# Patch embedding of later images as a further stream of the loop, with three images embedded ahead

**Trace summary.** How to read it: one execution, slowest core, us unless ns; L and a number is a source line. 1 busy time by engine, 2 the same in 40 slices (tenths; PEclk the granted TensorE clock), 3 DMA queues, 4 the chain that set the end, 5 groups by cost and what they waited for, 6 DMA issues and landing times.

```text
span 8444.3 us, 128971 instructions
## 1 busy us (share of the span) xinstructions
PE 7410.8 (88%) x44631; PEld 4512.5 (53%) x44631; DVE 5668.8 (67%) x10828; ACT 3950.7 (47%) x5076; POOL 1129.1 (13%) x951
## 2 busy tenths in 40 slices
PE   6995788899888888888998888888889989888887
PEld 6994455555555555455555555555445555555554
DVE  1004577767777777777777777777777777777777
ACT  0001255555454555555555444555555554544554
POOL 2222111101111111111110111111111010111111
PEclk9886699989998898889989998898899998998998
DMA  3331111111111111111111111111111111111111
GB/s 85 90 91 30 30 37 28 36 34 37 31 30 37 29 32 37 37 37 28 34 37 37 28 33 37 27 34 37 37 31 34 34 37 35 30 33 37 27 34 36
DMA packets 259665, 316.89 MB, mean 38 GB/s; under 512 B 32657, under 2 KB 246906, under 8 KB 258852
## 3 DMA queue, kind: packets, MB, share of 16 engines
q1 hardware_dynamic: 258852, 306.76, 15.2%
HBM read 193.24 MB, written 131.91 MB: 39 GB/s over the span
## 4 chain that ended last, share of the span: by engine, by line
PE 55%; DVE 19%; issue 8%; ACT 8%; POOL 1%; DVEq 0%; DMA 0%; ACTq 0%; SPq 0%; PEld 0%; POOLq 0%; PEldq 0%
PE PS L1739 17%; PE PS L1982 12%; PE PS L1748 8%; PE PS L1927 7%; ACT big L1236 4%; DVE smax L1667 3%; DVE decays L1327 3%; PE PS L1762 2%; PE PS L1836 2%; PE PS L1985 2%; DVE decays L1326 1%; DVE gated L1335 1%; DVE gated L1334 1%; PE PS L1866 1%; PE PS L1906 1%
## 5 line engine op out<-in xcount | busy, mean ns | idle before, releaser
L1667 DVE TENSOR_REDUCE smax<-PS 128x1 f32<-128x732 f32 (+1 forms) x2338 | 2110.4, 913 | 1082.9 <-PE PS L1985 876.4
L1236 ACT ACTIVATE big<-PS 128x732 f32<-128x732 f32 (+1 forms) x2304 | 1784.9, 778 | 2248.4 <-PE PS L1985 1464.3
L1982 PE MATMUL PS<-big 96*128 96x366 bf16 (+3 forms) x9284 | 2324.0, 349 | 533.0 <-DVE smax L1667 318.5
L1982 PEld LDWEIGHTS PS<-big 96*128 96x128 bf16 (+3 forms) x9284 | 869.3, 110 | 1818.3 <-DVE smax L1667 529.9
L1985 PE MATMUL PS<-negbig,identb 128*128 128x128 bf16 (+4 forms) x5416 | 1201.3, 223 | 0.0
L1927 PE MATMUL PS<-big,V 128*17 128x366 f32 (+1 forms) x9248 | 1056.5, 536 | 97.2 <-issue 72.2
L1985 PEld LDWEIGHTS PS<-negbig,identb 128*128 128x128 bf16 (+1 forms) x5416 | 590.8, 109 | 199.6 <-issue 64.6
L972 POOL TENSOR_SCALAR V<-Vn 128x384 f32<-128x384 f32 x98 | 95.2, 972 | 3904.6 <-ACT Vn L1139 3494.7
L1739 PE MATMUL PS<-xTE,w_in 96*128 96x366 f32 x1632 | 558.0, 489 | 24.2 <-DVE x L1361 11.2
L1739 PEld LDWEIGHTS PS<-xTE,w_in 96*128 96x128 f32 x1632 | 314.5, 198 | 229.0 <-issue 22.0
L1739 PE MATMUL PS<-xTY,w 96*128 96x366 f32 x1056 | 404.9, 507 | 8.5 <-ACT hotT L1154 8.5
(11 more groups left out here) (264 smaller groups left out, 10854.3 us busy)
## 6 DMA issues: line engine op xcount, KB each, us to landing
big<-scr_qk SPq DMA_DIRECT2D x1188, 91.5 KB, 3.3
scr_qk<-decays SPq DMA_DIRECT2D x132, 411.8 KB, 3.4
big<-in_x SPq DMA_DIRECT2D x34, 588.0 KB
scr_h<-hY SPq DMA_DIRECT2D x33, 576.0 KB, 2.8
hX<-scr_h SPq DMA_DIRECT2D x32, 576.0 KB, 3.7
scr_emb<-scr_tok SPq DMA_DIRECT2D x32, 546.8 KB
inner<-scr_emb SPq DMA_DIRECT2D x34, 480.0 KB
out<-hX SPq DMA_DIRECT2D x33, 480.0 KB
```

The source lines that it names most:

```text
L1236: a.activation(halves(PT[0:w, GH * (n % 2) + hh, :]), pv.wide(job, w), ACT.Exp).then_inc(pv.free(job), 1)
L1667: v.tensor_reduce(smax[0:w, hd, j:j + 1], pv.wide(job, w), AX.XY, ALU.max).then_inc(pv.free(job), 1)
L1982: ins = t.matmul(pv.slot(job)[0:w, c, 0:CW], lhsT=left[0:n_rows, 128 * j:128 * j + w], rhs=right[0:n_rows, c0:c0 + CW], start=True, stop=l ...
```

**Timings so far.**

| | us |
|---|---|
| median of 3 runs | 8436.73 |
| the profiled execution | 8446.32 |
| its span in the trace | 8444.3 |
| TensorE busy in the span | 7410.8 (88%) |
| VectorE busy | 5668.8 (67%) |
| ScalarE busy | 3950.7 (47%) |
| GpSimd busy | 1129.1 (13%) |
| mean clock granted to TensorE | 0.89 |

**Computes.**

```python
# the part that the change moves: x is (32, 3, 224, 224)
patches = lax.conv_general_dilated_patches(x, filter_shape=(16, 16), window_strides=(8, 8), ...)
tok = jnp.einsum('bnp,dp->bnd', patches, w) + b
out = jnp.concatenate([cls, tok], axis=1) + pos_embedding
...
# what the loop does with the tokens of an image
u = silu(conv(xn @ w_in));  h = R * S (scans over the tokens);  x = x + (y * silu(z)) @ w_out
x = x + ffn(x) (8 experts, one per token)
attn = softmax(q @ k.T * SCALE * (1 - temperature * eye));  x = x + (attn @ v) @ w_proj
x = x + tree_ffn(x)
```

**Change tried.** Only images 0 to 2 are embedded in the phase ahead. Each loop body i embeds image i + 3 (modulo 32, so the last three bodies embed images that are already done). The body's new jobs are: twelve transfers that bring the image in as strips of cells on 112 partitions, three sorting operations on GpSimd, 28 transposes in two PSUM jobs (fb1, fb2), two copies on ScalarE, the 36 products in three jobs (ft0 to ft2), three additions on VectorE, and the way out over scratch tensors. The pixels, the sorted cells and their transposes lie in the buffers of xTX and xTY, and the tokens in hX. The row of ones that xTX holds is written anew in each body. The beats in all tables are set anew; of these the diff shows only parts of Z_VECTOR, Y1_TENSOR and Y1_VECTOR (in Y2, for example, x2T goes from beat 0 to 1, x3T from 11 to 19, and the values v1 from 50 to 60; att0 goes from 5 to 13).

```diff
+NEAR = 3
+XQ = IMG // 4
...
-Z_VECTOR = [(0, "take"), (1, "heads_a"), (1, "heads_b"), (5, "att0"), (5, "att1"), (13, "ln4"), (37, "tree"),
-            (42, "coef"), (44, "out")]
...
-Y1_TENSOR = [(13, "xnT", ["xnT0", "xnT1"]), (15, "xz0", ["xz0"]), (19, "xz1", ["xz1"]), (31, "xz2", ["xz2"]),
-             (39, "proj", ["proj"]), (43, "dt0", ["dt0"]), (45, "dt1", ["dt1"]), (47, "dt2", ["dt2"]),
-             (48, "Cc", ["Cc"]), (48, "Bc", ["Bc"]), (56, "B15", ["B15"]), (61, "C15", ["C15"]),
-             (69, "tail", ["tail"]), (69, "mix0", ["mix0"]), (69, "mix1", ["mix1"])]
...
-Y1_VECTOR = [(3, "stats"), (11, "xn"), (16, "conv0_0"), (17, "conv0_1"), (19, "conv0_2"), (19, "conv0_3"),
-             (26, "conv1_0"), (27, "conv1_1"), (27, "conv1_2"), (30, "conv1_3"), (32, "conv2_0"), (34, "conv2_1"),
-             (36, "conv2_2"), (36, "conv2_3"), (43, "bd"), (45, "delta0"), (45, "cum0"), (46, "delta1"), (47, "cum1"),
-             (48, "delta2"), (48, "cum2"), (48, "g15a"), (50, "g15b"), (56, "e15a"), (57, "e15b"), (59, "e15s"),
-             (61, "e15c"), (63, "e15d"), (63, "main0a"), (64, "main0b"), (64, "main1a"), (64, "main1b"),
-             (65, "main2a"), (65, "main2b"), (67, "flag"), (69, "mix0"), (69, "mix1"), (71, "ln2")]
...
+Z_VECTOR = [(0, "take"), (2, "heads_a"), (2, "heads_b"), (13, "att0"), (13, "att1"), (14, "ln4"), (21, "tree"),
+            (23, "coef"), (42, "out")]
...
+Y1_TENSOR = [(21, "xnT", ["xnT0", "xnT1"]), (24, "xz0", ["xz0"]), (27, "xz1", ["xz1"]), (33, "xz2", ["xz2"]),
+             (43, "proj", ["proj"]), (55, "dt0", ["dt0"]), (55, "dt1", ["dt1"]), (57, "dt2", ["dt2"]),
+             (59, "Cc", ["Cc"]), (59, "Bc", ["Bc"]), (67, "B15", ["B15"]), (68, "C15", ["C15"]),
+             (72, "tail", ["tail"]), (72, "mix0", ["mix0"]), (72, "mix1", ["mix1"])]
...
+Y1_VECTOR = [(14, "stats"), (20, "xn"), (24, "conv0_0"), (26, "conv0_1"), (30, "conv0_2"), (30, "conv0_3"),
+             (33, "conv1_0"), (33, "conv1_1"), (34, "conv1_2"), (39, "conv1_3"), (40, "conv2_0"), (40, "conv2_1"),
+             (41, "conv2_2"), (41, "conv2_3"), (44, "bd"), (56, "delta0"), (56, "cum0"), (57, "delta1"), (57, "cum1"),
+             (58, "delta2"), (59, "cum2"), (60, "g15a"), (65, "g15b"), (67, "e15a"), (67, "e15b"), (67, "e15s"),
+             (68, "e15c"), (68, "e15d"), (69, "main0a"), (70, "main0b"), (70, "main1a"), (70, "main1b"),
+             (70, "main2a"), (70, "main2b"), (71, "flag"), (72, "mix0"), (72, "mix1"), (72, "ln2")]
...
+FRONT_TENSOR = [(68, "fb1", ["fb1"]), (69, "fb2", ["fb2"]), (71, "ft0", ["ft0"]), (71, "ft1", ["ft1"]),
+                (72, "ft2", ["ft2"])]
+FRONT_SCALAR = [(68, "fb1"), (69, "fb2")]
+FRONT_VECTOR = [(70, "ft0"), (70, "ft1"), (72, "ft2")]
...
-BODY = Places(merged_jobs(0, Z_TENSOR, Y2_TENSOR, VAL_TENSOR, Y1_TENSOR, GATE_TENSOR), [FIRST.turns[k] + LEADIN.turns[k] for k in range(SLOTS)])
+BODY = Places(merged_jobs(0, Z_TENSOR, Y2_TENSOR, VAL_TENSOR, Y1_TENSOR, GATE_TENSOR, FRONT_TENSOR), [FIRST.turns[k] + LEADIN.turns[k] for k in range(SLOTS)])
...
+        xTXY = sb("xTXY", [128, 4 * TW])
+        xTX = xTXY[0:KD + 1, 0:2 * TW].rearrange("p (m t) -> p m t", m=2)
+        xTY = xTXY[0:KD, 2 * TW:4 * TW].rearrange("p (m t) -> p m t", m=2)
+        w_tok = sb("w_tok", [128, FT, D])
+        w_tok1, w_tok2 = w_tok[:, 0:4, :], w_tok[:, 4:6, :]
+        px_raw = [xTXY[:, 8 * XQ * c:8 * XQ * c + 8 * w].rearrange("p (r w) -> p r w", w=w) for c, w in enumerate((XQ, XQ, XQ + 8))]
+        px_cell1 = xTXY[:, 4 * TW - 1408:4 * TW - 512].rearrange("p (x n) -> p x n", n=128)
+        px_cell2 = xTXY[:, 4 * TW - 512:4 * TW].rearrange("p (x n) -> p x n", n=64)
+        bl1 = xTXY[:, TW:TW + FLAT + 2]
+        bl2 = xTXY[:, TW + FLAT + 2:TW + 2 * FLAT + 2]
...
-                with sp.Fori(0, B // 2) as k:
-                    for p in range(2):
-                        sp.wait_ge(px_sorted, 2 * k + (p + 1))
-                        sp.sem_inc(waits_apart, 1)
-                        load((2 * k + (p + 2)) % B, p)
-                        sp.wait_ge(tok_moved[p], 16 * k + 16)
-                        sp.sem_inc(waits_apart, 1)
-                        sp.wait_ge(patch_taken, 6 * k + (3 * p + 6))
-                        store(p)
-                    for p in range(2):
-                        sp.wait_ge(tok_stored[p], 16 * k + 32)
-                        sp.sem_inc(waits_apart, 1)
-                        move(2 * k + p, p)
...
+                for n in range(NEAR):
+                    p, k = n % 2, n // 2
+                    if n + 2 < NEAR:
+                        sp.wait_ge(px_sorted, n + 1)
+                        load(n + 2)
+                    sp.wait_ge(patch_taken, 3 * n + 6)
+                    sp.dma_start(scr_tok[p].rearrange("(t p) d -> p t d", p=FP), toks[p][0:FP, :, :]).then_inc(tok_stored[p], 16)
+                    sp.wait_ge(tok_stored[p], 16 * k + 16)
+                    sp.dma_start(scr_emb[n, 2:T, :].rearrange("(y x) d -> x y d", x=OUT),
+                                 scr_tok[p].rearrange("(x y) d -> x y d", y=NY)[:, 0:OUT, :]).then_inc(first_moved[p], 16)
+                    sp.wait_ge(first_moved[p], 16 * k + 16)
+                sp.wait_ge(base_kept, 16)
...
+            def cells_of(n):
+
+                for xq in range(4):
+                    r0 = 64 * (xq // 2) + NY * (xq % 2)
+                    for c in range(C):
+                        w = XQ + (8 if c == 2 and xq < 3 else 0)
+                        sp.dma_start(px_raw[c][r0:r0 + NY, :, 0:w],
+                                     ap["x"][n, c].rearrange("(y r) w -> y r w", r=8)[:, :, XQ * xq:XQ * xq + w]) \
+                            .then_inc(cells_in, 16)
+
+            def tokens_out(i, image):
+
+                sp.wait_ge(free[BODY.slot["ft2"]], BODY.freed(i, "ft2"))
+                sp.sem_inc(waits_apart, 1)
+                sp.dma_start(scr_tok[2].rearrange("(t p) d -> p t d", p=FP), hX[0:FP, :, :]).then_inc(tok_out, 16)
+                sp.wait_ge(tok_out, at(i, "tok_out", 16))
+                sp.sem_inc(waits_apart, 1)
+                sp.dma_start(scr_emb[image, 2:T, :].rearrange("(y x) d -> x y d", x=OUT),
+                             scr_tok[2].rearrange("(x y) d -> x y d", y=NY)[:, 0:OUT, :]).then_inc(tok_moved, 16)
+
+            sp.sem_inc(tok_moved, 16)
...
+                sp.wait_ge(tok_moved, at(i, "tok_moved", 16))
+                sp.sem_inc(waits_apart, 1)
                 load_emb((i + 2) % B)
...
+                cells_of((i + NEAR) % B)
+                sp.wait_ge(out_stored, at(i, "out_stored", 32))
+                sp.sem_inc(waits_apart, 1)
+                sp.dma_start(hX[0:FP, :, :], scr_base.rearrange("(t p) d -> p t d", p=FP)).then_inc(base_in, 16)
                 shift_in_place(i, 2, BODY, i)
                 stacks_in(i + 1, 1, i)
                 shift_in_place(i + 1, 0, BODY, i)
-                sp.wait_ge(out_stored, at(i, "out_stored", 32))
-                sp.sem_inc(waits_apart, 1)
+                tokens_out(i, (i + NEAR) % B)
                 sp.dma_start(hX[:, :, :], scr_h[i]).then_inc(hx_in, 16)
                 stacks_in(i + 1, 2, i)
...
+                if i is not None:
+                    sort_cells(i, pv)
...
+            def sort_cells(i, pv):
+
+                for job in ("v1", "k1"):
+                    g.wait_ge(pv.free(job), pv.freed(job))
+                    g.sem_inc(waits_apart, 1)
+                g.wait_ge(cells_in, at(i, "cells_in", 192))
+                g.sem_inc(waits_apart, 1)
+                for c, (px, k) in enumerate(((px_cell1, 0), (px_cell1, 1), (px_cell2, 0))):
+                    x = 8 if c == 2 else 7
+                    ins = g.tensor_scalar(px[0:120, :, 64 * k:64 * k + 64].rearrange("p x (r s) -> p r x s", s=8),
+                                          px_raw[c][0:120].rearrange("p r (x s) -> p r x s", x=x), 1.0, 0.0, ALU.mult, ALU.add)
+                ins.then_inc(cells_sorted, 1)
+                g.wait_ge(cells_sorted, at(i, "cells_sorted", 1))
+                g.sem_inc(waits_apart, 1)
+                g.memset(xTX[KD:KD + 1, 0, :], 1.0).then_inc(row_of_ones, 1)
+                g.wait_ge(row_of_ones, at(i, "row_of_ones", AHEAD + 1))
+                g.sem_inc(waits_apart, 1)
+
+            g.sem_inc(row_of_ones, AHEAD)
...
+            def front_scalar(i, pv):
+
+                yield "fb1"
+                a.wait_ge(pv.full("fb1"), pv.filled("fb1"))
+                a.activation(bl1[:, 0:FLAT].rearrange("p (b n) -> p b n", b=2), pv.slot("fb1")[:, :, 0:FLAT // 2],
+                             ACT.Copy).then_inc(pv.free("fb1"), 1)
+                yield "fb2"
+                a.wait_ge(pv.full("fb2"), pv.filled("fb2"))
+                a.activation(bl2[:, 0:FLAT].rearrange("p (b n) -> p b n", b=2), pv.slot("fb2")[:, :, 0:FLAT // 2],
+                             ACT.Copy).then_inc(pv.free("fb2"), 1)
...
+            def front_vector(i, pv):
+
+                for q in range(3):
+                    job = f"ft{q}"
```

(161 more changed lines are left out.)

29 lines of the change are left out of this document (2 added, 27 removed), and 6 rows, old and new, of the table Y2_TENSOR.

**Estimate beforehand.** TensorE was taken as the limit both ahead of the loop and in it. From 8437 us, 550 us go ahead of the loop and 384 us come in the bodies: 8271, rounded to 8270 us, 80% range 8130 to 8420.

**Effect.** Slower: a run takes 3.3% more time than it did.

The kernel became slower: 8727.92 us (median of 4 runs, 8698.04 to 8735.05) against 8440.01 us before, a ratio of 1.0334 (95% interval 1.0302 to 1.0365).

A forecast was written before the change was run, and what follows sets the result against it.

The forecast's parts named there:

- The step that failed: Loop body: twelve small new transfers per image, spread over a body with transfer share 0.14, should be hidden.
- The gain ahead of the loop: Phase ahead of the loop: 29 of 32 images removed at 19.5 us each, 565 us, less 15: 550 us go.
- the 15 us taken off for a poorer overlap: Phase ahead: the three images left overlap poorly, as each store and move is waited for; estimated 15 us given back.
- The body without the late shift rows: Loop: bodies of about 242.5 us against 230.5 us before, +384 us in all.
- two thirds of the added TensorE work as the cost: Loop body: a third of the added 18 us hidden by less idle time and a higher clock, as beats move.
- The added TensorE work: Each loop body: 72 passes, 15.6 us, and 28 transposes, about 2 to 3 us; 18 us of TensorE.
- The way to a slower kernel: Loop body: delayed hX and last stack, five extra jobs on three PSUM slots; 249 us, kernel 8480 us; slower: 0.15.

**Why the prediction was wrong.**

- **Main cause.** SyncE issues its transfers in the order in which they are written. The change put twelve pixel loads and the load of the base between the stores of the output and the way of the shift rows into Qs. The twelve hold the queue for 12.1 us, and TensorE, which needs those rows for the last four heads, stands still 11.2 us in each of 32 bodies (357.9 us in all). With the twelve loads issued behind the shift rows, together with the load of the base, and nothing else changed, the kernel took 8192.69 us in place of 8727.92, and 3% less than the 8441 us before the change. The 535 us are 16.6 us per body: 12.3 of idle time and 4.2 of TensorE work that ran slower. The granted clock was 0.50 to 0.54 in the 7.5 us right behind the standstill, and 1.00 behind the same rows in the kernel with the loads moved.
- **The step that failed** was that the new transfers are spread over a body whose transfer engines are busy 14% of the time, and should be hidden; they were put at 0 us. They cost 16.6 us per body. The twelve loads are not spread but issued back to back. The engines' share (0.18 afterwards) was not the limit; the order and the issue time of one queue were, and the step did not ask what stands behind the new loads. The Trainium skill, page "DMA: Bandwidth & Descriptors", section "Issuing engines are not separate DMA queues", says that the time a sequencer needs to initiate a transfer is usually small relative to the transfer. For the loads of 91.5 KB of the head stacks (the other operands of the attention scores) this case agrees, with 0.55 us of issuing against a median of 4.2 us to their landing. For the pixel loads of 49 to 56 KB it was 1.01 us each, and no row has their landing; twelve in a row ahead of an urgent transfer were what cost the time.
- **The gain ahead of the loop** was forecast as 550 us from 19.5 us per image. It was 571 us; this step held, though the 15 us taken off for a poorer overlap of the three images left do not show.
- **The body without the late shift rows** was forecast at 242.5 us, 12 us more than before. With the loads moved it was 240.1 us, and the kernel's 8193 us lie within the stated 8130 to 8420 us. The size was near, and that was luck, since the reason was another: the forecast took two thirds of the added TensorE work as the cost, with the new jobs in a full stretch of TensorE where they fill no hole. With the new tables but no new stream a body was already 243.3 us, with TensorE waiting 13.1 us at its end, at the test of a flag that VectorE sets (whether the scans need a further step), and with 60 of the 72 product passes left out of the kernel after the change a body did not become shorter (257.9 against 256.7 us, one run). So the tables alone cost 12.8 us per body. With the stream added and its loads moved, idle time is 24.5 us per body in place of 36.0 and that wait is gone: the stream fills the hole that the tables open and costs nothing beyond them.
- **The added TensorE work** was put at 18 us per body; its rows have 15.1 us. In the kernel with the loads moved, busy time rose by only 9.0 us over that before (215.6 against 206.6), at a clock of 0.93 against 0.90.
- **The way to a slower kernel** was named as a late hX, a late last stack and crowded PSUM slots, with 249 us per body. Those parts of the change are all still there in the kernel of 240.1 us, so they are not what made it slow.
- **Left open.** The clock right behind the standstill accounts for about 3.6 of the 4.2 us of slower work per body by an estimate (3.5 us at 0.50 and 4.0 us at 0.54, set against 1.00); no run separates it from the order in which jobs then fall. What the twelve loads cost once they stand behind the shift rows was not measured by itself, and which of the moved beats opens the hole at the body's end was not tried.

In sums: 26.2 us per body = 12.8 (tables) - 3.2 (tables and stream together, less the tables alone) + 16.6 (the loads ahead of the shift rows).

**What to carry to other kernels.**

A queue that issues transfers in order is a resource of its own: before adding transfers to it, read in its timeline what stands behind them and when that is needed, and put bulk loads behind the transfer that an engine waits for next. The mean share of busy transfer engines did not show this here. A standstill of the engine that sets the pace can cost more than its length: here 11.2 us of waiting went with a body 16.6 us longer, and TensorE came back at a clock of 0.50. And where work is put into a schedule, compare with the schedule alone before counting it as a cost or as hidden.

**What the hardware showed that was not expected.**

- A load of 49 to 56 KB in rows of 56 or 64 floats held the issuing queue 1.01 us (12.14 us for twelve), while the twelve loads of 91.5 KB of the head stacks next to them took 6.54 us, 0.55 us each. That the small pieces are the reason was not tested.
- TensorE's standstill of 1.6 us per body (no pixel loads, base load still ahead of the shift rows) went with a body 3.7 us longer than with all of them behind, and one of 11.2 us with 16.6 us. TensorE's granted clock was 0.50 in the 3.5 us behind the long one and 1.00 some 8 us after its end.
- Taking 60 matmul passes out of a body made it no shorter and went with a mean granted clock of ten bodies of 0.88 in place of 0.90 (one run).
